# A decoder on eight cores: more state-space units from copied steps, bias parts on another engine, a new order

**Profiler page.** How to read it: one execution, slowest core, us unless ns; L and a number is a source line. 1 busy time by engine, 2 the same in 40 slices (tenths; PEclk the granted TensorE clock), 3 DMA queues, 4 the chain that set the end, 5 groups by cost and what they waited for, 6 DMA issues and landing times.

```text
span 176.6 us, 3733 instructions; the slowest of 8 cores (173.2 to 176.6 us)
## 1 busy us (share of the span) xinstructions
PE 153.7 (87%) x1080; PEld 115.9 (66%) x1080; DVE 108.1 (61%) x283; ACT 67.9 (38%) x181; POOL 45.1 (26%) x63
## 2 busy tenths in 40 slices
PE   6988999989999988865879677999999999989950
PEld 6768867547677455753644566847578788868950
DVE  0097657854487998693978965979544423242443
ACT  3003444424246526474222236483243652213411
POOL 8256240210010000094500100468241120043310
PEclk9999999999999999999997999999999999999996
DMA  4899999940000000280000000652800001810002
GB/s 132 220 293 336 340 285 369 353 148 0 4 0 0 2 4 0 57 206 10 2 6 0 0 0 30 148 99 68 169 0 4 2 0 44 169 34 0 0 4 59
DMA packets 8931, 15.87 MB, mean 90 GB/s; under 512 B 720, under 2 KB 6640, under 8 KB 8272
## 3 DMA queue, kind: packets, MB, share of 16 engines
q1 hardware_dynamic: 8480, 15.36, 30.8%
q10 hardware_dynamic: 432, 0.27, 0.6%
HBM read 15.08 MB, written 0.56 MB: 89 GB/s over the span
## 4 chain that ended last, share of the span: by engine, by line
PE 57%; DVE 15%; DMA 10%; issue 9%; ACT 5%; SPq 1%; DVEq 1%; ACTq 0%
PE bank L569 9%; PE bank L592 6%; PE bank L374 6%; DMA experts<-kept_leaves 4%; PE bank L418 4%; DMA copies<-kept_steps 4%; DVE experts L902 4%; PE bank L447 3%; PE bank L600 3%; PE bank L285 3%; PE bank L382 3%; PE bank L394 2%; PE bank L299 2%; PE bank L307 2%; DVE mx L793 2%
## 5 line engine op out<-in xcount | busy, mean ns | idle before, releaser
L569 PE MATMUL bank<-xT,trees 128*128 128x256 f32 x96 | 28.7, 386 | 1.6 <-DVE experts L950 1.1
L1286 POOL TENSOR_TENSOR experts<-experts,pt 128x512 f32<-128x512 f32 x14 | 17.4, 1270 | 37.9 <-DVE experts L902 37.7
L569 PEld LDWEIGHTS bank<-xT,trees 128*128 128x128 f32 x96 | 17.0, 190 | 5.4 <-issue 3.5
L1188 ACT ACTIVATE experts<-bank,pack_scan 128x256 f32<-128x256 f32 x24 | 11.4, 475 | 21.3 <-PE bank L569 14.3
L1292 POOL TENSOR_TENSOR experts<-experts 128x256 f32<-128x256 f32 x16 | 10.7, 669 | 33.8 <-ACT experts L1188 20.8
L592 PE MATMUL bank<-experts,trees 128*128 128x256 f32 x64 | 19.3, 385 | 0.0
L902 DVE TENSOR_TENSOR_SCAN experts<-experts,bank 128x512 f32<-128x512 f32 x16 | 18.5, 1202 | 0.3 <-DVE bank L893 0.3
L374 PE MATMUL bank<-kblk,qrow 128*128 128x512 f32 x32 | 16.5, 604 | 0.0
L950 DVE SCALAR_TENSOR_TENSOR experts<-bank,nfb,experts 128x256 f32<-128x256 f32 x16 | 7.7, 482 | 12.7 <-PE bank L569 7.6
L1073 ACT ACTIVATE pt<-bank 128x512 f32<-128x512 f32 x16 | 9.5, 594 | 12.6 <-PE bank L394 6.4
L793 DVE TENSOR_REDUCE mx<-bank 128x4 f32<-128x512 f32 x16 | 11.0, 687 | 5.4 <-PE bank L374 5.4
(11 more groups left out here) (196 smaller groups left out, 281.6 us busy)
## 6 DMA issues: line engine op xcount, KB each, us to landing
experts<-in_experts SPq DMA_DIRECT2D x2, 2048.0 KB, 17.7
trees<-in_trees SPq DMA_DIRECT2D x1, 3072.0 KB, 31.1
copies<-kept_steps SPq DMA_DIRECT2D x8, 256.0 KB, 4.4
experts<-kept_leaves SPq DMA_DIRECT2D x8, 256.0 KB, 7.5
pack_bits<-in_bits SPq DMA_DIRECT2D x1, 864.0 KB, 22.5
pack_heads<-in_heads SPq DMA_DIRECT2D x1, 643.5 KB, 8.1
pack_mlp<-in_mlp SPq DMA_DIRECT2D x1, 521.0 KB, 9.3
pack_scan<-in_scan SPq DMA_DIRECT2D x1, 333.5 KB, 20.6
```

What stands on the lines that cost most here:

```text
L569: m = MM(P[h][k % 2][:, 0:T], fw1[:, f, c, :], xT[h][:], start=True, stop=(k >= KEPT))
L1188: A(hid[h][k % HIDS], P[h][k % 2][:, 0:T], ACT.Relu, bias=fb1[:, k:k + 1]).then_inc(hid_act[h], 1)
L1286: Q.tensor_tensor(by_seq(hs[h][u % STATES], T), by_seq(hs[h][u % STATES], T), bc[h][:, T:2 * T].unsqueeze(1).to_broadcast([128, 2, T]), AL ...
```

**Old kernel.**

| what | before |
|---|---|
| median of 3 runs | 179.12 us (176.51 to 193.71) |
| profiled execution | 178.13 us |
| its span on the slowest core | 176.6 us |
| spans of the 8 cores | 173.2 to 176.6 us |
| PE busy | 153.7 us, 87% |
| DVE busy | 108.1 us, 61% |
| ACT busy | 67.9 us, 38% |
| POOL busy | 45.1 us, 26% |
| DMA moved | 15.87 MB |

**Computes.**

```python
# state-space block, 16 states n for each channel d (what the kernel computes of it)
dt    = DT_MIN + (DT_MAX - DT_MIN) * softplus(z)        # steps, 128 channels x tokens
decay = exp(dt[d, t] * A[d, n])                         # 16 x 128 rows = 8 units of 2 x 128 rows
h[t]  = decay[t] * h[t-1] + dt*u[d, t] * B[t, n]        # scan over the 128 tokens
y     = sum_n h * C[t, n] + Dp * u
# tree of depth 4, three times (q, k, v)
sel        = one_hot(leaf, 16)
hidden_all = relu(x @ w1 + b1)
out        = (hidden_all * sel) @ w2 + sel @ b2
```

**Modification.** Half 1 takes six of its eight units (2 to 7) from copied steps, half 0 four (4 to 7) as before. The copies keep four buffers, used in turn, so that the last two of half 1 wait for the exponentials of its units 2 and 3. The bias's split into three parts goes from VectorE to GpSimd, behind half 0's products with C; its addition stays on VectorE, in `add_biases`. The orders of PE, VectorE, ScalarE and GpSimd are written anew, with 19 calls of `fill` in place of 22. The orders are cut to the parts around the two scans.

```diff
 DG = 8
 UNITS = 8
 RATES, STATES = 3, 5
-ON_PE = 4
-COPIES = UNITS - ON_PE
+ON_PE = (4, 2)
+COPIES = 4
...
-        SD_BIAS, SD_LANE, SD_AREP, SD_LEAF, SD_C2, SD_B2 = 1, 2, 3, 4, 5, 6
+        SD_BIAS, SD_LANE, SD_AREP, SD_LEAF, SD_C2 = 1, 2, 3, 4, 5
         SA_ARATE, SA_GROUPS, SA_SCALE = 1, 2, 3
-        SC_GATHER, SC_ALANE, SC_STARTS = 1, 2, 3
+        SC_GATHER, SC_ALANE, SC_STARTS, SC_HIGH, SC_REST, SC_MID, SC_B2 = 1, 2, 3, 4, 5, 6, 8
...
+        def slot(h, u):
+
+            n = sum(UNITS - p for p in ON_PE[:h]) + u - ON_PE[h]
+            return n % COPIES, n // COPIES + 1
...
-                if h:
-                    sp.wait_ge(rate_exp[0], UNITS)
-                for u in range(ON_PE, UNITS):
+                for u in range(ON_PE[h], UNITS):
+                    s, use = slot(h, u)
+                    if use == 2:
+                        sp.wait_ge(rate_exp[0], ON_PE[0] + s + 1)
+                    if use == 3:
+                        sp.wait_ge(rate_exp[1], ON_PE[1] + s + 1)
                     first = DG * groups(u)[0]
                     rows = kept_steps[h][first:first + 2 * DG].rearrange("(d i) t -> d (i t)", d=DG)
-                    sp.dma_start(copies[u - ON_PE][:], rows.unsqueeze(0).to_broadcast([NS, DG, 2 * T])).then_inc(copied[u - ON_PE], 16)
+                    sp.dma_start(copies[s][:], rows.unsqueeze(0).to_broadcast([NS, DG, 2 * T])).then_inc(copied[s], 16)
             for h in range(HALVES):
...
                 if k == 0:
-                    pe.wait_ge(set_dve, SD_B2)
+                    pe.wait_ge(set_pool, SC_B2)
...
-            scores_turn(1, 7); values(1, 1); ssm_gather(0, 0); fill(1, 3, 256); mlp_in(1); fold_leaves(); mlp_out(1)
-            ssm_gather(0, 1); fill(1, 3, 256); ssm_turn(0); turn(1, 2); fill(0, 1, 256); moe_logits(1)
-            moe_experts(1, 0); moe_experts(1, 1); moe_experts(1, 2); moe_experts(1, 3); fill(0, 1, 256)
-            fill(0, 1, 256); fill(0, 1, 256); turn(0, 4); att_scores(0, 0); fill(0, 1, 256); fill(0, 1, 256)
-            fill(0, 1, 256); att_turn(0, 0); fill(0, 1, 256); fill(0, 1, 256); fill(0, 1, 256); att_out(0, 0)
-            fill(0, 1, 256); fill(0, 1, 256); fill(0, 1, 256); fill(0, 1, 256); turn(1, 3); ssm_in(1); turn(0, 5)
-            ssm_rates(1, 0); ssm_inp(1); ssm_rates(1, 1); tree_nodes(0); tree_hidden(0, 0); ssm_rates(1, 2)
-            fill(0, 1, 256); ssm_rates(1, 3); tree_hidden(0, 1); tree_mask(0, 0); tree_mask(0, 1); tree_sel(0)
-            tree_hidden(0, 2); tree_mask(0, 2); tree_leaves(0, 0); tree_hidden(0, 3); tree_mask(0, 3)
...
+            ssm_gather(0, 0); fill(1, 3, 256); mlp_in(1); mlp_out(1); fold_leaves(); ssm_gather(0, 1); fill(1, 3, 256)
+            fill(1, 3, 256); ssm_turn(0); turn(1, 2); fill(1, 3, 256); moe_logits(1); fill(0, 1, 256)
+            moe_experts(1, 0); moe_experts(1, 1); fill(0, 1, 256); turn(0, 4); moe_experts(1, 2); moe_experts(1, 3)
+            att_scores(0, 0); fill(0, 1, 256); fill(0, 1, 256); att_turn(0, 0); fill(0, 1, 256); fill(0, 1, 256)
+            fill(0, 1, 256); att_out(0, 0); fill(0, 1, 256); fill(0, 1, 256); fill(0, 1, 256); fill(0, 1, 256)
+            turn(1, 3); ssm_in(1); ssm_rates(1, 0); ssm_inp(1); ssm_rates(1, 1); turn(0, 5); tree_nodes(0)
+            fill(0, 1, 256); fill(0, 1, 256); tree_hidden(0, 0); tree_hidden(0, 1); tree_mask(0, 0); tree_mask(0, 1)
+            tree_sel(0); tree_hidden(0, 2); tree_mask(0, 2); tree_leaves(0, 0); tree_hidden(0, 3); tree_mask(0, 3)
...
-            def split_b2():
+            def add_biases():
 
                 dve.wait_ge(pack_in["mlp"], 16)
-                dve.wait_ge(zeros_set, 2)
                 dve.wait_ge(moe_ps, 3)
                 V.tensor_tensor(fb2[:, D:], P[0][3][0:LEAVES, T:T + 2 * D], fb2[:, D:], ALU.add).then_inc(set_dve, 1)
-                dve.wait_ge(set_dve, SD_C2)
-                step(0, V.tensor_copy(b2parts[0:LEAVES], fb2))
-                own(0)
-                step(0, V.tensor_tensor(b2rest[:], fb2, b2parts[0:LEAVES], ALU.subtract))
-                own(0)
-                step(0, V.tensor_copy(b2mid[:], b2rest[:]))
-                own(0)
-                V.tensor_copy(b2parts[32:32 + LEAVES], b2mid[:])
-                V.tensor_tensor(b2parts[64:64 + LEAVES], b2rest[:], b2mid[:], ALU.subtract).then_inc(set_dve, 1)
 
             def lanes():
 
@@ -960,36 +956,37 @@
 
             warm_zero(); attn0_bias(0, 0); attn0_bias(0, 1); attn0_sin(0); attn0_bias(1, 0); attn0_rot(0)
...
-            moe_combine(0, 6); moe_combine(0, 7); score_max(1, 5); ln_stats(0, 2); ln_aggr(0); score_shift(1, 5)
-            normalize(0, 2); score_max(1, 6); score_shift(1, 6); score_max(1, 7); score_shift(1, 7); ssm_relu(0)
-            ssm_base(0); ssm_dt(0); ssm_dtu(0); ssm_ic(0); ssm_scan(0, 0); ssm_scan(0, 1); ssm_scan(0, 2)
-            ssm_scan(0, 3); ssm_scan(0, 4); heads_out(1); ssm_scan(0, 5); ssm_scan(0, 6); mlp_relu(1); ssm_scan(0, 7)
-            ssm_hc(0, 7); mlp_sum(1); ln_stats(1, 1); ln_aggr(1); ssm_y(0); normalize(1, 1); ssm_sum(0); split_b2()
-            moe_top(1); ln_stats(0, 3); moe_index(1); ln_aggr(0); moe_index_float(1); moe_one_hot(1); moe_gate_sum(1)
-            moe_both(1); moe_gate_inv(1); normalize(0, 3); moe_gates(1); moe_combine(1, 0); moe_combine(1, 1)
-            moe_combine(1, 2); moe_combine(1, 3); moe_combine(1, 4); att_max(0, 0); moe_combine(1, 5)
-            moe_combine(1, 6); moe_combine(1, 7); ln_stats(1, 2); ln_aggr(1); att_inv(0, 0); att_sum(0, 0)
...
+            moe_both(0); moe_gate_inv(0); moe_gates(0); moe_combine(0, 0); moe_combine(0, 1); moe_combine(0, 2)
+            moe_combine(0, 3); score_max(1, 4); moe_combine(0, 4); score_shift(1, 4); moe_combine(0, 5)
+            moe_combine(0, 6); moe_combine(0, 7); ln_stats(0, 2); ln_aggr(0); normalize(0, 2); score_max(1, 5)
+            score_shift(1, 5); score_max(1, 6); ssm_relu(0); score_shift(1, 6); ssm_base(0); ssm_dt(0); ssm_dtu(0)
+            score_max(1, 7); score_shift(1, 7); ssm_ic(0); ssm_scan(0, 0); ssm_scan(0, 1); ssm_scan(0, 2)
+            ssm_scan(0, 3); ssm_scan(0, 4); heads_out(1); ssm_scan(0, 5); mlp_relu(1); ssm_scan(0, 6); ssm_scan(0, 7)
+            mlp_sum(1); ssm_hc(0, 7); ln_stats(1, 1); ln_aggr(1); ssm_y(0); normalize(1, 1); ssm_sum(0)
+            ln_stats(0, 3); ln_aggr(0); moe_top(1); moe_index(1); moe_index_float(1); moe_one_hot(1); moe_gate_sum(1)
+            moe_both(1); normalize(0, 3); moe_gate_inv(1); moe_gates(1); add_biases(); moe_combine(1, 0)
+            moe_combine(1, 1); moe_combine(1, 2); moe_combine(1, 3); moe_combine(1, 4); att_max(0, 0)
+            moe_combine(1, 5); moe_combine(1, 6); moe_combine(1, 7); att_inv(0, 0); ln_stats(1, 2); ln_aggr(1)
+            normalize(1, 2); att_sum(0, 0); ln_stats(0, 4); ssm_relu(1); ssm_base(1); ln_aggr(0); ssm_dt(1)
+            ssm_dtu(1); ssm_ic(1); normalize(0, 4); ssm_scan(1, 0); ssm_scan(1, 1); tree_bits(0); ssm_scan(1, 2)
...
-                if u < ON_PE:
+                if u < ON_PE[h]:
                     act.wait_ge(rate_ps[h], u + 1)
                     i = A(by_seq(to)[:, :, 1:], by_seq(P[h][(0, 3)[u % 2]][:])[:, :, 1:], ACT.Exp)
                 else:
-                    s = u - ON_PE
+                    s, use = slot(h, u)
                     act.wait_ge(set_act, SA_SCALE)
-                    act.wait_ge(copied[s], 16 * (h + 1))
+                    act.wait_ge(copied[s], 16 * use)
                     for i, g in enumerate(groups(u)):
...
+            def split_b2():
+
+                pool.wait_ge(zeros_set, 2)
+                pool.wait_ge(set_dve, SD_C2)
+                pool.wait_ge(set_pool, SC_STARTS)
+                Q.tensor_copy(b2parts[0:LEAVES], fb2).then_inc(set_pool, 1)
+                pool.wait_ge(set_pool, SC_HIGH)
+                Q.tensor_tensor(b2rest[:], fb2, b2parts[0:LEAVES], ALU.subtract).then_inc(set_pool, 1)
+                pool.wait_ge(set_pool, SC_REST)
+                Q.tensor_copy(b2mid[:], b2rest[:]).then_inc(set_pool, 1)
+                pool.wait_ge(set_pool, SC_MID)
+                Q.tensor_copy(b2parts[32:32 + LEAVES], b2mid[:]).then_inc(set_pool, 1)
+                Q.tensor_tensor(b2parts[64:64 + LEAVES], b2rest[:], b2mid[:], ALU.subtract).then_inc(set_pool, 1)
+                pool.wait_ge(set_pool, SC_B2)
...
+            heads_res(1); scan_masks(); scan_weights(); zero_starts(); ssm_hc(0, 0); ssm_hc(0, 1); ssm_hc(0, 2)
+            ssm_hc(0, 3); ssm_hc(0, 4); ssm_hc(0, 5); ssm_hc(0, 6); split_b2(); att_res(0); ssm_hc(1, 0); ssm_hc(1, 1)
```

More of the change, by code:

```diff
@@ L123, in decoder @@
         alane, gather = sb("alane", [D, NS * DG]), sb("gather", [128, HQ * 40])
-        adecs, ascale = sb("adecs", [D, 2 * ON_PE, NS * DG]), sb("ascale", [128, D // DG])
+        adecs, ascale = sb("adecs", [D, 2 * ON_PE[0], NS * DG]), sb("ascale", [128, D // DG])
         kept_steps = [nc.dram_tensor(f"kept_steps{h}", (D, T), F32).ap() for h in range(HALVES)]
@@ L542, in fold_leaves @@
```

(86 more changed lines are left out.)

29 lines of the change are left out of this document (removed).

**Predicted.** It took TensorE to wait on chains of short operations between the two halves' state-space scans, and to be nearly full from half 1's scan on. Sum: 178.0 - 2.3 - 1.4 + 1.0 = 175.3 us, range 172.3 to 178.9.

**Effect.** Run time went up by 2.2%.

| | before | after |
|---|---|---|
| median | 178.51 us, 4 runs | 181.64 us, 4 runs (180.78 to 182.80) |
| ratio | 1 | 1.0225, 95% interval 1.0178 to 1.0272 |
| profiled execution, its slowest core's span | 178.13 and 176.6 us | 182.80 and 181.2 us |
| median span of the 8 cores | 173.85 us | 179.1 us |
| matmul instructions on the slowest core | 1080 | 1070 |

The kernel became slower by 2.25%. The ten matmul instructions fewer are eight of half 1's units 2 and 3 and the two of one `fill`: TensorE's order has 25 calls of `fill` in place of 26, and not 19 in place of 22.

A forecast was written before the change was run, and what follows sets the result against it.

The forecast's parts named there:

- the rest of the new order: Whole kernel: the reordered engine queues beyond the counted moves, put at zero, as were the four matmuls leaving TensorE.
- Bias parts off VectorE: Ahead of half 1's gates: five short VectorE bias operations move to GpSimd, off the path, 2.3 us less.
- A score pair behind half 0's steps: Between half 0's normalization and steps: one of four score pairs, two VectorE operations, now follows the steps, 1.4 us less.
- Third scan later by 1.0 us: Half 1's scans: the third unit now needs a copy, so its scan starts later, 1.0 us more.
- half a landing: Half 1's first copy: the 2.0 us delay from a median 4.4 us landing was halved to 1.0 us, an estimate.
- The way to the other side: Scans and leaf masks slip some 6 us behind late copies and queued leaf rows, 180 us; slower by over 2%: 0.08.

**Why the prediction was wrong.**

It gave 175.3 us, 1.5% faster than the 178 us it started from; the kernel took 181.64, 2.25% slower. Of the sum's three terms two held roughly, one gave nothing, and the loss came from what it had put at zero in a half sentence.

**The failed step: "the rest of the new order, I put at zero".** The main cause of the outcome is the new order, at places that have nothing to do with the number of copies or with the biases. ScalarE takes half 1's keys out of PSUM earlier, GpSimd's 1.90 us product of them with the head mask starts 0.32 us behind VectorE's first normalization, and the normalization's pair of operations takes 2.30 us in place of 0.60. This one ScalarE move, put into the kernel before, gives 1.0159 of its time (1.0115 to 1.0202); the changed kernel goes from 1.0225 to 1.0132 when GpSimd's product is held back until the normalization is written, and the pair is then back at 0.60 us. By these two the collision costs between 0.9 and 1.6%. It delays the first attention scores by about 2.4 us, and it costs again by the TensorE clock, which falls behind the 1.65 us wait on six of eight cores.

The next 0.8% are two further waits of the new order. TensorE idles 2.19 us in one stretch ahead of the first matmuls that sum half 0's scanned states (2.44 with GpSimd's product held back), where it had idled 0.89 and 1.23 us. And on some cores it waits up to 2.50 us for leaf rows, whose masks stand behind waiting exponentials on ScalarE. Behind each the clock falls on some of the eight cores, four matmuls of 1.03 us then take up to 1.92, and the slowest core is the time. With the product held back, five matmuls whose result nobody reads put into the idle stretch and the second mask copy moved ahead of the exponentials, the ratio went from 1.0132 to 1.0056. One edit at a time did not pay where it was tried: with the product held back and ten narrow matmuls in the idle stretch alone, the ratio was 1.0180, and the clock fell on two of eight cores at the wait for leaf rows; the mask copy alone, with the collision left in, gave 1.0274. How the 0.8% is shared between the two waits is not shown, and the remaining 0.56% stays open.

**Bias parts off VectorE: 2.3 us forecast, about 1.8 came.** From half 1's first normalization of this stretch (lines 737 and 733 of the two kernels) to the store of its steps, core 3 needs 107.00 - 88.41 = 18.59 us before and 108.71 - 91.95 = 16.76 after. This agrees with the mechanism; the rest of that stretch changed its order too, so 1.8 us is the stretch's gain, and the share of the bias parts in it is not told apart.

**A score pair behind half 0's steps: 1.4 us forecast, nothing came.** From the normalization to the store of the steps it is 71.08 - 65.96 = 5.12 us before (core 5) and 73.30 - 68.19 = 5.11 us after (core 2). The premise was misread from the order: two score pairs, not four, stand between this normalization and the steps before (those of scores 6 and 7), and two after (5 and 6); pair 7 went behind the steps and pair 5, which had stood ahead of the normalization, came in. Nor did the steps hang on VectorE's queue at their end. VectorE's last operation on them, first before, then after:

```profile
70.57 0.42 DVE L882 SCALAR_TENSOR_TENSOR pt<-pt 128x256 f32<-128x256 f32 x1 [0.18 <-ACT pt L1139]
```

```profile
72.78 0.42 DVE L878 SCALAR_TENSOR_TENSOR pt<-pt 128x256 f32<-128x256 f32 x1 [0.18 <-ACT pt L1136]
```

Both wait for ScalarE's logarithm at the end of a chain of four ScalarE operations. That the pairs filled time in which VectorE would have waited anyway is argued from this bracket, which was in the trace of before; no run took a pair away.

**Third scan later by 1.0 us: 1.5 came** (6.75 us after the steps in place of 5.27). The estimate by half a landing was near enough. No cost of it can be seen at the end: with GpSimd's product held back, half 1's units 2 and 3 back on TensorE and the mask copy moved ahead, the kernel is at 1.0100 (1.0061 to 1.0139) where it was at 1.0132 (1.0078 to 1.0186), as two units' matmuls then precede the masks. Within this noise the copies are neutral; what they cost with all clock falls taken away was not measured.

**The way to the other side**, copies that land late and leaf rows that queue behind them, 180 us, was named with the right sign and the wrong place: leaf rows did come late, but through ScalarE's order, and moving the second mask copy ahead alone brought 2.1 us at the store and none at the end (1.0274, 1.0166 to 1.0381).
